# Order of the sync queue in the delta stage, and reciprocal roots as powers on GpSimd

### What is the reference?

```python
def l2norm(x):
    return x * jax.lax.rsqrt(jnp.sum(x * x, -1, keepdims=True) + 1e-06)
...
mu = jnp.mean(x, -1, keepdims=True)
var = jnp.mean((x - mu) ** 2, -1, keepdims=True)
normed = (x - mu) * jax.lax.rsqrt(var + EPS) * ln_w + ln_b
q = causal_conv_silu(normed @ Wq, conv_q)
k = causal_conv_silu(normed @ Wk, conv_k)
v = causal_conv_silu(normed @ Wv, conv_v)
...
q = l2norm(q.reshape(B, T, H, HK)) * HK ** (-0.5)
k = l2norm(k.reshape(B, T, H, HK))
...
x = _layernorm(x + attn(x))
x = _layernorm(x + cross_attn(x, ctx))
x = _layernorm(x + ffn(x))
```

### Which lines change?

In the delta stage the sync engine's order at slots 13 to 15 of a chunk is: store XT16, load the next scores' inputs of batch 3, load T_all, store X16, load U_all. Before, both stores came first, and both loads of the inverses last. In the project stage and the cross stage the layer norm's reciprocal root, and in the project stage the l2norm's, are computed on GpSimd by an addition and a power of -0.5, in place of a square root on ScalarE and a reciprocal on VectorE.

```diff
+            def deviations(n):
+                if const(n) and n > LAST:
+                    return
+                pool.wait_ge(var_done, n + 1)
+                pool.wait_ge(xn_done, n)
+                nc.gpsimd.tensor_tensor(rstd[:], mv[:, :, 1], small[:], ALU.add).then_inc(var_up, 1)
+                pool.wait_ge(var_up, n + 1)
+                nc.gpsimd.tensor_tensor(rstd[:], rstd[:], powers[:, :, 0], ALU.pow).then_inc(rstd_done, 1)
...
+                    deviations(n + 2)
                     if b == 0:
...
-                    pool.wait_ge(norm_r, n * 2 + 2)
+                    pool.wait_ge(ss_done, n + 1)
+                    nc.gpsimd.tensor_tensor(rn[:], ss[:], floors[:], ALU.add).then_inc(norm_r, 1)
+                    pool.wait_ge(norm_r, n * 3 + 1)
+                    nc.gpsimd.tensor_tensor(rn[:], rn[:], powers[:], ALU.pow).then_inc(norm_r, 1)
+                    pool.wait_ge(norm_r, n * 3 + 2)
+                    nc.gpsimd.tensor_tensor(rn[:], rn[:], scales[:], ALU.mult).then_inc(norm_r, 1)
+                    pool.wait_ge(norm_r, n * 3 + 3)
...
-                        if j == NCT:
-                            block_sd(n + 2)
                         if j == NCT + 2:
                             normalise(n + 2, b)
-                            act.wait_ge(ss_done, n + 1)
-                            nc.scalar.activation(rn[:], ss[:], ACT.Sqrt, bias=eps[:, 1:2]).then_inc(norm_sd, 1)
...
-                dve.wait_ge(sd_done, n + 1)
-                nc.vector.reciprocal(rstd[:], rstd[:]).then_inc(rstd_done, 1)
                 dve.wait_ge(rstd_done, n + 1)
...
-                    dve.wait_ge(norm_sd, n + 1)
-                    nc.vector.reciprocal(rn[:], rn[:]).then_inc(norm_r, 1)
-                    dve.wait_ge(norm_r, n * 2 + 1)
-                    nc.vector.tensor_scalar(rn[:, :, 0:H], rn[:, :, 0:H], HK ** -0.5, None, ALU.mult
-                                            ).then_inc(norm_r, 1)
                     logits_out(n + 1)
...
                 if f == 13:
-                    inverses_out(c)
-                if c + 1 < CHUNKS and f in (4, 8, 12, 15):
-                    next_scores((4, 8, 12, 15).index(f), c)
+                    inverses_out(c, 1)
+                if c + 1 < CHUNKS and f in (4, 8, 12, 13):
+                    next_scores((4, 8, 12, 13).index(f), c)
+                if f == 13:
+                    inverses_in(c, 1)
+                    inverses_out(c, 0)
                 if f == 15:
-                    inverses_in(c)
+                    inverses_in(c, 0)
...
+            def x2_deviations(n):
+                pool.wait_ge(mv_done, n + 1)
+                if n:
+                    pool.wait_ge(x2_done, n)
+                nc.gpsimd.tensor_scalar(rstd[:], mv[:, :, 1], EPS, None, ALU.add).then_inc(var_up, 1)
+                pool.wait_ge(var_up, n + 1)
+                nc.gpsimd.tensor_tensor(rstd[:], rstd[:], powers[:], ALU.pow).then_inc(r_done, 1)
...
                     if g + 1 < TILE_N:
                         add_mask(g + 1)
+                    if n and t == 0:
+                        x2_deviations(n - 1)
...
                     if t == 0 and n:
-                        x2_sd(n - 1)
                         x2_norm(n - 1)
```

More of the change, by code:

```diff
@@ L120, in project_stage @@
         neg_rate = sb("neg_rate", [P, H])
-        eps = sb("eps1", [P, 2])
         xin = [sb(f"xin{b}", [P, BLK, D]) for b in range(2)]
@@ L134, in project_stage @@
         rn = sb("rn1", [P, BLK, 2 * H])
+        powers, floors, scales = [sb(f"{k}1", [P, BLK, 2 * H]) for k in ("powers", "floors", "scales")]
+        small = sb("small1", [P, BLK])
         ba = sb("ba1", [P, BLOCKS, BLK, 2 * H])
@@ L157, in project_stage @@
         var_done = sem("var_done")
-        sd_done = sem("sd_done")
+        var_up = sem("var_up")
         rstd_done = sem("rstd_done")
@@ L176, in project_stage @@
         ss_done = sem("ss_done")
-        norm_sd = sem("norm_sd")
         norm_r = sem("norm_r")
@@ L271, in _ @@
         def _(pool):
-            nc.gpsimd.memset(eps[:, 0:1], EPS).then_inc(consts_set, 1)
-            nc.gpsimd.memset(eps[:, 1:2], NORM_EPS).then_inc(consts_set, 1)
-            nc.gpsimd.memset(conv_in[0][:, :, 0:TAPS - 1], 0.0).then_inc(consts_set, 1)
+            nc.gpsimd.memset(powers[:], -0.5).then_inc(consts_set, 1)
+            nc.gpsimd.memset(floors[:], NORM_EPS).then_inc(consts_set, 1)
+            nc.gpsimd.memset(scales[:, :, 0:H], HK ** -0.5).then_inc(consts_set, 1)
+            nc.gpsimd.memset(scales[:, :, H:2 * H], 1.0).then_inc(consts_set, 1)
+            nc.gpsimd.memset(small[:], EPS).then_inc(consts_set, 1)
+            nc.gpsimd.memset(conv_in[0][:, :, 0:TAPS - 1], 0.0).then_inc(consts_set, 1)
+            def deviations(n):
[6 more added lines that the diff above has]
+                nc.gpsimd.tensor_tensor(rstd[:], rstd[:], powers[:, :, 0], ALU.pow).then_inc(rstd_done, 1)
             def squares(i):
@@ L300, in squares @@
                                             ALU.mult).then_inc(scaled, 1)
+            pool.wait_ge(consts_set, 6)
+            for n in range(2):
+                deviations(n)
             pairs(pool, squares)
@@ L391, in _ @@
         def _(act):
[L392 to L397, removed]
             def normalise(n, b):
@@ L422, in gate_exponentials @@
                 nc.scalar.activation(sm[:, 2], sm[:, 1], ACT.Exp, scale=-1.0).then_inc(exps_done, 1)
-            act.wait_ge(consts_set, 3)
-            block_sd(0)
+            act.wait_ge(consts_set, 6)
             normalise(0, 0)
@@ L428, in _ @@
             x_out(0, 0)
-            block_sd(1)
             normalise(1, 1)
@@ L505, in moments @@
                 dve.wait_ge(stats_done, n * BLK + BLK)
-                dve.wait_ge(sd_done, n)
+                dve.wait_ge(shift_done, n)
                 nc.vector.sem_inc(stats_seen, 1)
@@ L826, in diagonals_in, with inverses_out, inverses_in @@
                 sp.dma_start(N16[:, 0:LANE], lanes).then_inc(n_in, 16)
-            def inverses_out(c):
+            def inverses_out(c, k):
+                t, out, back = ((X16, u_out, u_in), (XT16, t_out, t_in))[k]
                 sp.wait_ge(base_done, c + 1)
                 if c:
-                    sp.wait_ge(u_in, c * 16)
-                    sp.wait_ge(t_in, c * 16)
+                    sp.wait_ge(back, c * 16)
                 else:
                     sp.wait_ge(img_set, 32)
[L835 to L841, removed]
-                if c:
[L843 to L849, removed]
+                for n in range(NB):
+                    part, lo = slice(n * B0, (n + 1) * B0), n % (NB // 2) * B0
+                    sp.dma_start(image[k, part, :, lo:lo + B0].rearrange("r u c -> u r c"),
+                                 t[part, 0:LANE].rearrange("u (r c) -> u r c", r=B0)).then_inc(out, 16)
+            def inverses_in(c, k):
+                last, out, t, back = ((y6_done, u_out, U_all, u_in), (z6_done, t_out, T_all, t_in))[k]
+                if c:
+                    sp.wait_ge(last, at(c - 1, BATCH - 1))
+                sp.wait_ge(out, (c + 1) * NB * 16)
+                sp.dma_start(t[:], image[k]).then_inc(back, 16)
             def next_scores(b, c):
@@ L1597, in cross_stage @@
         eps = sb("eps4", [P, 2])
+        powers = sb("powers4", [P, BLK])
         xq = late[:, 2 * QN + XN:2 * QN + XN + BLK * D].rearrange("p (t d) -> p t d", t=BLK)
@@ L1642, in cross_stage @@
                  "ss_done ss_sb ssT_done rq_half rq_done sc_done sc_taken masked mx_done sub_done exp_done sum_done "
-                 "den_done scaled tr_done tr_taken at_done y_done st_done mv_done sd_done r_done sh_done x2_done "
+                 "den_done scaled tr_done tr_taken at_done y_done st_done mv_done var_up r_done sh_done x2_done "
                  "x2T_done x2T_sb lg_done lg_sb cn_done").split()
@@ L1646, in cross_stage @@
          ss_done, ss_sb, ssT_done, rq_half, rq_done, sc_done, sc_taken, masked, mx_done, sub_done, exp_done, sum_done,
-         den_done, scaled, tr_done, tr_taken, at_done, y_done, st_done, mv_done, sd_done, r_done, sh_done, x2_done,
+         den_done, scaled, tr_done, tr_taken, at_done, y_done, st_done, mv_done, var_up, r_done, sh_done, x2_done,
          x2T_done, x2T_sb, lg_done, lg_sb, cn_done) = [sem(f"x_{n}") for n in names]
@@ L1710, in _ @@
         def _(pool):
-            nc.gpsimd.memset(eps[:, 0:1], EPS).then_inc(set_up, 1)
+            nc.gpsimd.memset(powers[:], -0.5).then_inc(set_up, 1)
             nc.gpsimd.memset(eps[:, 1:2], XD * EPS).then_inc(set_up, 1)
@@ L1756, in _ @@
                         add_mask(g + 1)
+                    if n and t == 0:
+                        x2_deviations(n - 1)
                     if n >= 2 and t in (1, 2):
                         listed_rows(n - 2, (2 * t - 2, 2 * t - 1))
+            x2_deviations(BLOCKS - 1)
             for m in (BLOCKS - 2, BLOCKS - 1):
@@ L1967, in weights_out @@
```

(6 more changed lines are left out.)

### What did one profiled run look like?

The page is one execution under the profiler, slowest core; times in us unless marked ns, Lnnn a source line. Parts: engine busy times, 40 slices in busy tenths (PEclk is TensorE's granted clock), DMA queues, the critical chain, the costliest instruction groups (busy, mean ns, idle before and its releaser), DMA issues. The chain is left out here.

```text
span 1863.4 us, 30904 instructions
## 1 busy us (share of the span) xinstructions
PE 1554.2 (83%) x10698; PEld 1101.8 (59%) x10698; DVE 1110.4 (60%) x2374; ACT 806.4 (43%) x1698; POOL 577.9 (31%) x512
## 2 busy tenths in 40 slices
PE   7998962478998889995799999998629999999980
PEld 4454531467887778763477676777516666666650
DVE  5787882456766666462256777777634555555545
ACT  5878760123433334453445555554303333333324
POOL 0222134212222221101144555455443333333330
PEclk9899985678999989997999999999759999999995
DMA  3232327545454543416201323100601111111117
GB/s 98 101 135 85 140 91 162 153 109 136 98 148 130 137 127 83 157 59 209 74 23 57 122 80 121 35 13 24 221 15 41 47 46 46 46 46 46 47 38 270
DMA packets 188842, 177.73 MB, mean 95 GB/s; under 512 B 88359, under 2 KB 147419, under 8 KB 188571
## 3 DMA queue, kind: packets, MB, share of 16 engines
q1 hardware_dynamic: 174075, 148.70, 26.4%
q0 software_dynamic: 10400, 22.95, 3.8%
q10 hardware_dynamic: 4224, 4.19, 0.6%
HBM read 115.68 MB, written 60.11 MB: 94 GB/s over the span
## 5 line engine op out<-in xcount | busy, mean ns | idle before, releaser
L594 DVE SCALAR_TENSOR_TENSOR conv_y<-conv_in,taps,conv_y 128x512 f32<-128x512 f32 x192 | 170.0, 903 | 31.0 <-ACT conv_y L453 26.2
L2418 ACT ACTIVATE xsT<-pX 128x256 f32<-128x256 f32 x71 | 27.2, 383 | 303.4 <-PE pX L2363 303.4
L2339 POOL DMA_INDIRECT y<-o,idx x71 | 83.4, 1175 | 241.9 <-DVE o L2482 234.1
L1782 PE MATMUL xQ<-late,last 128*128 128x512 f32 x256 | 126.9, 619 | 16.2 <-ACT late L1938 7.8
L2374 PE MATMUL pG<-w_gu,xsT 128*128 x284 | 135.5, 600 | 1.2 <-ACT xsT L2418 1.1
L2395 PE MATMUL pD<-late,hT 128*128 x568 | 134.2, 379 | 0.0
L2374 PE MATMUL pU<-w_gu,xsT 128*128 x284 | 134.1, 595 | 0.0
L359 PE MATMUL ps_j<-xnT,w_qkv 128*128 128x512 f32 x256 | 129.7, 643 | 1.8 <-ACT conv_y L453 1.8
L1748 POOL TENSOR_TENSOR sc<-sc,den 128x1232 f32<-128x1232 f32 x32 | 72.0, 2249 | 175.8 <-DVE den L2164 175.7
L2395 PEld LDWEIGHTS pD<-late,hT 128*128 128x128 f32 x568 | 102.5, 190 | 11.0
L2478 DVE TENSOR_TENSOR o<-pD,late 128x256 f32<-128x256 f32 x71 | 30.1, 424 | 121.5 <-PE pD L2395 121.5
(11 more groups left out here) (338 smaller groups left out, 3748.2 us busy)
## 6 DMA issues: line engine op xcount, KB each, us to landing
qkvg<-tok SPq DMA_DIRECT2D x8, 2048.0 KB, 6.6
qkvg<-gate SPq DMA_DIRECT2D x8, 1024.0 KB, 8.8
steps<-step SPq DMA_DIRECT2D x32, 256.0 KB, 4.2
qks<-qkvg SPq DMA_DIRECT2D x32, 256.0 KB, 4.6
vb<-qkvg SPq DMA_DIRECT2D x32, 256.0 KB, 4.8
gt<-qkvg SPq DMA_DIRECT2D x32, 256.0 KB, 2.9
y<-y SPq DMA_DIRECT2D x16, 512.0 KB, 8.1
vw<-even SPq DMA_DIRECT2D x4, 1232.0 KB
```

The source lines that it names most:

```text
L594: y = nc.vector.scalar_tensor_tensor(conv_y[m % 4][:], conv_in[b][:, m, k:k + BT], taps[:, m, k:k + 1], conv_y[m % 4][:], ALU.mult, ALU.add)
L1782: mm = pe.matmul(Q[:], w_q[:, c, j * P:(j + 1) * P], x1T[:, c, :], start=c == 0, stop=c == KD - 1)
L2339: nc.gpsimd.indirect_dma_start(out=s["y"].rearrange("t p d -> (t p) d"), out_offset=bass.IndirectOffsetOnAxis(ap=idx[j % 8][:, 0:1], axis= ...
```

### How fast was the old version?

| what | us |
|---|---|
| median of 3 runs (1864.38 to 1873.36) | 1866.28 |
| the profiled execution, its own time | 1865.24 |
| its span in the profile | 1863.4 |
| TensorE matmul busy in the span | 1554.2 (83%) |
| VectorE busy | 1110.4 (60%) |
| ScalarE busy | 806.4 (43%) |
| GpSimd busy | 577.9 (31%) |

### What was predicted before the run?

It took as binding TensorE's wait for keys (delta stage), VectorE's for ScalarE (project) and TensorE's for a query (cross). Terms of 31, 24 and 7 us sum to 62: 1866 - 62 = 1804 us, between 1774 and 1835 us.

### What happened to the run time?

Run time went down by 3.4%.

The changed kernel takes 1804.5 us (median; 1800.48 to 1807.81) beside 1865.35 us for the kernel before in the same comparison: 61 us less, a ratio of 0.9664 with a 95% interval of 0.963 to 0.9697. Its profiled execution has a span of 1798.6 us. It was the fastest of four (1800.48 us), so the two traces lie 64.8 us apart, a little more than the medians.

A forecast was written before the change was run, and what follows sets the result against it.

The forecast's parts named there:

- The mechanism: Delta stage: the store of X16 holds up the keys' load; moving it behind brings keys and T_all about 4.9 us earlier.
- 31 us for the delta stage: Delta stage: keys about 4.9 us earlier, seven times, is 34 us; counted as 31 us for work close behind.
- 24 us for the project stage: Project stage: roots on GpSimd spare VectorE's wait for ScalarE, 3.5 us at each of seven block boundaries.
- Cross stage, 7 us: Cross stage: one root and two table loads fewer per block shrink TensorE's query wait, seven of 1 us.
- The price of a power: GpSimd: a power for 4 or 32 elements of a partition takes a microsecond or two, covered by idle time.
- the way to a slower kernel: Project and cross stages: a 32-element power over 15 us makes GpSimd bind, about 1885 us; slower by over 0.5%: chance 0.03.

### Why the prediction met the sum and missed its terms

The prediction named 1804 us and 1804.5 us were measured, but its terms were 31, 24 and 7 us and the stages gave 49.8, 3.4 and 12.3 us in the two traces. Two errors cancelled; that the sum came out within a microsecond is luck.

- **The main cause of the outcome is the order of the sync engine's queue in the delta stage.** With that order alone the kernel took 1819.71 us beside 1864.41 us, 44.7 us of the 61. The mechanism, that the store of X16 (the inverted blocks, on their way to device memory) held up the load of the next keys of batch 3, was right: with nothing but this load and the small ones that go with it moved ahead of the store TensorE's wait for them fell from 46.6 to 10.4 us and the kernel took 1837.71 us, 26.7 us less.
- **Mis-sized: 31 us for the delta stage.** As idle time of TensorE the term was near: the idle time of the stage fell from 104.2 to 71.6 us, 32.6 us less, and the wait for the keys in it from 46.6 to 15.0 us. What the term took for unchanged is the speed of the work around the pause. The same 6121 matmuls of the stage were busy for 468.85 us before and 451.62 us after, at a granted clock of 0.88 and 0.91; right behind a pause of 5.54 us in one chunk the granted clock was 0.50, and eight matmuls took 3.62 us that took 1.89 us in the changed kernel, at 1.00. The prediction also let T_all (the transposed blocks, on their way back) come earlier without a price of its own. That isn't a gain on top, but a condition: with only the keys moved ahead TensorE waited 17.9 us for T_all, and 18.0 us of the order's 44.7 us were missing.
- **The step that failed: 24 us for the project stage.** It said that VectorE's wait for ScalarE ahead of the convolutions, 3.70 us in one block, would be gained at each of seven block boundaries (3.5 us of it), because on GpSimd the roots lie beside the path.
  - The row was not typical: the wait was 3.70 us at two of the seven boundaries and 2.3 to 2.4 us at the others, 18.9 us in all.
  - The wait didn't go: it was 18.4 us in all after the change, with 28 of 38 table loads gone. ScalarE now waited for TensorE's projections, 50.3 us in place of 37.0 us. At the two boundaries where the first eight projections took 3.60 us, at a granted clock of 1.00, VectorE waited 1.29 and 1.45 us; at the other five, where they took 4.60 to 6.19 us at a lower clock, it waited 2.82 to 3.50 us. That the clock makes the difference is read from the trace; no run isolates it. What went was another wait, 11.5 us for the square root of the l2norm ahead of VectorE's own reciprocal.
  - GpSimd's work doesn't lie beside the path. Its scaling of q and k, 3.62 us, had run largely inside VectorE's waits; after the change it ran beside the convolutions, whose mean rose from 903 to 977 ns, 14.2 us for 192 of them. Cutting the scaling down took 14 us out of the project stage of the changed kernel (300.0 to 286.0 us; about 9 us by the ratios of the whole times, whose intervals just overlap) and nothing out of the kernel before (ratio 0.9998, 0.9978 to 1.0018). The power itself is not to blame: replacing its 5.4 us by a product of 0.25 us left the kernel at 1803.47 us.
  - Even with the scaling cut the powers gain 16.7 us (302.7 to 286.0 us) and not 24. TensorE was idle for only 17.7 of the 242 us from 20 to 262 us before, so a gain of 24 us would have needed faster matmuls too.
- **Cross stage, 7 us:** TensorE's idle time ahead of the queries fell by 7.3 us, from 16.2 to 8.9 us, which is the wait that the prediction named. Its idle time in the whole stage was 83.9 to 84.5 us in the four kernels with the old root and 76.3 to 77.9 us in the four with the power. So the term was right as idle time. The stage lost 12.3 us in the kernel after and 8.5 us with the powers alone (514.9 to 506.4 us); the rest is matmul time, which differs by some us between kernels with the same code.
- **The price of a power:** a microsecond or two was expected. For 4 elements of a partition it is 1.0 to 1.4 us, for 32 it is 5.4 us. GpSimd's idle time covered it all the same (without the power of the l2norm the kernel took 1803.47 us), so the way to a slower kernel, a power of over 15 us, was not there.

The Trainium skill, page "GPSIMD Engine Reference", section "Specifications", says that GpSimd shares its SBUF interfaces with VectorE and contends with VectorE instructions that have two SBUF inputs. The trace agrees: a convolution reads two tiles from SBUF, and one that began beside the scaling took 3.99 us, against 0.75 us alone. By that sentence alone the 24 us would have been doubtful.

### What carries over to other kernels?

In a queue that issues in order, list for each load which store stands ahead of it and who waits for what it brings; move all the loads that bind, since with the first one moved the second takes over (26.7 us for the keys, 18.0 us more for T_all). A pause of TensorE costs more than its length if the granted clock falls with it (here 17.2 us beside 32.6 us). Before you count an engine's wait as gain, look at who would release it next, at every place where it stands and not in one row, and at what another engine does meanwhile: if the two disturb each other, the wait was where the other's work ran free. And where a sum comes out right, check its terms by stage: here a shortfall of 21 us hid behind a surplus of 19 us.

### What did the runs show of the hardware?

- A power on GpSimd is dear for each element: 5437 ns for 128x32 and 1320 ns for 128x4 in the project stage, so about 147 ns for each further element of a partition (an estimate, (5437 - 1320) / 28), where a product of 128x32 took 250 to 390 ns. While it ran, VectorE's convolutions were not slowed (0.78 us each).
- Beside GpSimd's product of 128x2048 the convolutions were not all slowed a little: one of them took 3.99 us and ended 0.54 us behind the product, and those behind it took 0.75 us again.
- Which of the two began first shows in the product: it took 3.62 us in the seven blocks where, without the power of the l2norm, it began ahead of the convolutions, and 3.94 to 4.11 us in the seven blocks of the kernel after where convolutions were already running.
- A table load of ScalarE in the project stage took 1283 ns, and behind each of the six loads between 150 and 182 us of the kernel before the next instruction began within 0.02 us.
- The granted clock of TensorE was 1.00 before a pause of 5.54 us and 0.50 in the 3.4 us behind it; in the same 50 us of the trace it was 0.86 on average with such a pause in each chunk and 0.99 without.
